# A decoder layer in two parts: the order of the second query product and the first scores on TensorE

## The diff under test

In step 6 of both lists `xq.1` stands ahead of `scores.0` instead of behind it. `xq` is a step of TensorE alone; `scores` is one of TensorE and VectorE; the order of VectorE, ScalarE and GpSimd's steps among themselves is what it was.

```diff
@@ SCHEDULE
-        pT.6.0 pT.6.1 keys xq.0 norm.7 qe.0 ys.3 pT.6.2 scores.0 xq.1 qe.1 y.3 gate.2 exps.0.0 ga.2 exps.0.1 split.3
+        pT.6.0 pT.6.1 keys xq.0 norm.7 qe.0 ys.3 pT.6.2 xq.1 scores.0 qe.1 y.3 gate.2 exps.0.0 ga.2 exps.0.1 split.3
@@ FILL
-        pT.6.0 pT.6.1 xq.0 qe.0 gate.1 norm.7 ys.3 x2T.3 ga.1 pT.6.2 keys scores.0 xq.1 qe.1 y.3 gate.2 exps.0.0 ga.2 exps.0.1 split.3
+        pT.6.0 pT.6.1 xq.0 qe.0 gate.1 norm.7 ys.3 x2T.3 ga.1 pT.6.2 keys xq.1 scores.0 qe.1 y.3 gate.2 exps.0.0 ga.2 exps.0.1 split.3
```

## The program it belongs to

```python
def reference(x, ctx, mask, ...):                 # x: 4 x 2048 x 512, ctx: 4 x 154 x 512
    x = layernorm(x + causal_attention(x))        # one head, ALiBi
    # cross attention: 16 heads of 32, 154 keys
    v = (ctx @ Wv.T).reshape(N, -1, 16, 32); k = (ctx @ Wk.T).reshape(N, -1, 16, 32)
    q = (x @ Wq.T).reshape(N, Sq, 16, 32)
    scores = where(mask == 0, -1e20, einsum('nqhd,nkhd->nhqk', q, k))
    attn = softmax(scores / sqrt(32))
    x = layernorm(x + einsum('nhqk,nkhd->nqhd', attn, v).reshape(N, Sq, 512) @ Wo.T)
    # mixture of 8 experts, inner width 32, two chosen for each row
    x = layernorm(x + ffn(x))                     # (stands for V + the weighted experts, V = x @ Wv.T + bv)
    return x
```

## The kernel as it stood

| what | value |
|---|---|
| time, median of 3 runs | 2635.81 us (2633.16 to 2636.9) |
| the profiled execution, its own time | 2635.54 us |
| its span in the profile | 2634.0 us |
| TensorE matmul busy | 2499.5 us (95%) |
| TensorE weight load busy | 2010.4 us (76%) |
| VectorE busy | 1372.1 us (52%) |
| ScalarE busy | 1195.7 us (45%) |
| GpSimd busy | 806.3 us (31%) |
| mean granted clock of TensorE | 0.985 |

### Profiler output for the unedited kernel

How to read it: one execution, slowest core, us unless ns; L and a number is a source line. 1 busy time by engine, 2 the same in 40 slices (tenths; PEclk the granted TensorE clock), 3 DMA queues, 4 the chain that set the end, 5 groups by cost and what they waited for, 6 DMA issues and landing times.

```text
span 2634.0 us, 47285 instructions
## 1 busy us (share of the span) xinstructions
PE 2499.5 (95%) x14760; PEld 2010.4 (76%) x14760; DVE 1372.1 (52%) x4751; ACT 1195.7 (45%) x3491; POOL 806.3 (31%) x1288
## 2 busy tenths in 40 slices
PE   8999999999999999999768999999999999999997
PEld 4788878888788887888546777777777777777775
DVE  1443435443454335443345666655666655666654
ACT  1222223222222222221277766667666667666652
POOL 2121111221122112211213444444444444444444
PEclk9999999999999999999879999999999999999999
DMA  4331123211231113211612323122323123223101
GB/s 147 111 94 53 49 64 105 72 49 56 79 104 59 44 53 109 76 50 47 167 39 63 75 64 74 43 65 70 73 64 74 39 68 70 66 71 74 38 26 39
DMA packets 129242, 183.32 MB, mean 70 GB/s; under 512 B 11490, under 2 KB 80227, under 8 KB 129124
## 3 DMA queue, kind: packets, MB, share of 16 engines
q1 hardware_dynamic: 102308, 93.80, 14.5%
q0 software_dynamic: 26816, 87.94, 10.3%
HBM read 110.56 MB, written 71.14 MB: 69 GB/s over the span
## 4 chain that ended last, share of the span: by engine, by line
PE 40%; ACT 5%; DVE 3%; issue 2%; POOL 1%; DMA 0%; ACTq 0%; DVEq 0%; POOLq 0%
PE p_mmp L56 9%; PE p_mmp L58 8%; PE p_mmp L57 8%; PE p_trp L1177 3%; ACT post_probs L1286 3%; PE p_mmp L1201 3%; PE p_mmp L1199 2%; PE p_scores L1164 2%; PE p_trp L1134 2%; DVE post_probs L1369 1%; PE p_trp L1188 1%; PE p_trp L1181 1%; ACT post_hT_hi L1253 1%; ACT post_qT L1302 1%; DVE post_hT_lo L1348 1%
## 5 line engine op out<-in xcount | busy, mean ns | idle before, releaser
L1286 ACT ACTIVATE post_probs<-post_probs,post_shift 128x154 f32<-128x154 f32 x1024 | 418.3, 412 | 120.2 <-DVE post_shift L1372 113.3
L591 ACT ACTIVATE attn_pT_hi<-a_trp 128x512 fp32r<-128x512 f32 (+3 forms) x160 | 85.0, 532 | 563.4 <-PE a_trp L520 563.4
L1369 DVE CUSTOM_DVE_ANT_0 post_probs<-p_scores,post_mask_row 128x154 f32<-128x154 f32 x1024 | 254.2, 316 | 71.7 <-PE p_scores L1164 66.2
L56 PE MATMUL scores<-attn_xT_hi,attn_qT_lo 128*128 128x512 f32 (+3 forms) x640 | 229.6, 359 | 9.4 <-issue 5.0
L58 PE MATMUL scores<-attn_xT_hi,attn_qT_hi 128*128 128x512 f32 (+3 forms) x640 | 229.6, 359 | 0.0
L57 PE MATMUL scores<-attn_xT_lo,attn_qT_hi 128*128 128x512 f32 (+3 forms) x640 | 229.2, 358 | 0.0
L56 PE MATMUL a_mmp<-attn_v_hi,attn_pT_lo 128*128 128x512 f32 x544 | 221.1, 407 | 1.8 <-DVE attn_pT_lo L665 1.8
L58 PE MATMUL a_mmp<-attn_v_hi,attn_pT_hi 128*128 128x512 f32 x544 | 213.1, 392 | 0.0
L57 PE MATMUL a_mmp<-attn_v_lo,attn_pT_hi 128*128 128x512 f32 x544 | 212.4, 390 | 0.0
L673 DVE CUSTOM_DVE_ANT_0 attn_probs<-scores,attn_alibi 128x512 f32<-128x512 f32 (+3 forms) x160 | 97.8, 611 | 191.9 <-PE scores L58 186.5
L1286 ACT ACTIVATION_READ_ACCUMULATOR post_probs<-post_probs,post_shift 128x1 f32 x1024 | 192.7, 188 | 0.0
(11 more groups left out here) (244 smaller groups left out, 6444.9 us busy)
## 6 DMA issues: line engine op xcount, KB each, us to landing
attn_x_in<-xT_tiles_in SPq DMA_DIRECT2D x64, 256.0 KB, 2.8
attn_res<-x_rows_in POOLq DMA_DIRECT2D x64, 256.0 KB, 3.0
x<-attn_res POOLq DMA_DIRECT2D x64, 256.0 KB, 2.3
x1T_hi<-attn_x1T_hi POOLq DMA_DIRECT2D x64, 256.0 KB, 2.8
x1T_lo<-attn_x1T_lo POOLq DMA_DIRECT2D x64, 256.0 KB, 3.1
post_x1T_hi<-x1T_hi SPq DMA_DIRECT2D x64, 256.0 KB, 5.0
post_x1T_lo<-x1T_lo SPq DMA_DIRECT2D x64, 256.0 KB, 7.3
post_x_res<-x SPq DMA_DIRECT2D x64, 256.0 KB, 2.7
```

The lines of the kernel that those rows point to most:

```text
L56: pe.matmul(out, ll, rh, start=start, stop=False, skip_group_check=skip)
L591: act.activation(pT[m % 2][0][:, 0:w], trp[bank_of("tr", kind, key)][:, 0:w], ACT.Copy) \
L1286: act.activation(head, head, ACT.Exp, bias=shift[:, at % 2, j:j + 1], scale=float(DH) ** -0.5, accum_out=row_sum[:, at % 2, j:j + 1]).then ...
L1369: dve.tensor_tensor_reduce(probs[n % 2][:, j, :], scores[:, j % 4, at:at + CTX], mask_row[:], 1.0, CUT, ALU.add, ALU.max, row_max[:, j:j + ...
```

## Timing with the edit

The kernel now needs 1.1% more time.

| | before | after |
|---|---|---|
| time, median | 2635.19 us (2633.16 to 2636.9, 4 runs) | 2663.53 us (2661.37 to 2666.49, 4 runs) |
| ratio | | 1.0111, 95% interval 1.0099 to 1.0123 |
| the profiled execution, its own time | 2635.54 us | 2661.37 us |
| its span | 2634.0 us | 2659.8 us |
| TensorE matmul busy | 2499.5 us | 2512.1 us |

The change makes the kernel 28 us slower. TensorE executes the same 14760 matmuls and is busy 12.6 us longer: waits alone cannot do that.

A forecast was written before the change was run, and what follows sets the result against it. The prediction took TensorE and ScalarE both to bound the changed stretch, with ScalarE's chain setting TensorE's time at the end transposes. 13 to 15 groups times 0.9 to 1.0 us, 12 to 15 us, gave 2648 us, range 2639 to 2654.

The forecast's parts named there:

- the waits that it named: TensorE's end transposes wait for the bank ScalarE's copy frees, 0.34 us, growing to about 2 us; ScalarE's exponentials wait for VectorE's shift.
- The reorder covers TensorE's pause of 0.59 us, with 0.16 us of issue behind it, ahead of the first scores.: Ahead of the next group's first scores, the second query product covers the wait for ScalarE's query copy; TensorE gains 0.75 us.
- ScalarE's exponentials start 1.0 us later, held by VectorE's shift.: At the group's first exponentials, the shift is ready near 1600.6, so ScalarE begins near 1600.7 instead of 1599.73.
- TensorE goes on by just that delay later, and nothing behind takes it back.: Behind the end transposes, TensorE goes on 1.0 us later each group; being busy nearly throughout, it recovers nothing.
- the forecast sum: Loss over the groups with this place: 13 to 15 times 0.9 to 1.0 us, 12 to 15 us.
- The gain of 0.75 us only lengthens that wait, to about 2 us.: At TensorE's end transposes, the gain only lengthens the 0.34 us wait for ScalarE's bank copy, to about 2 us.

## Review

### Why the prediction was right in its direction and wrong in its size

The prediction said: slower, because ScalarE and not TensorE sets the time behind the change; 2648 us, 12 to 15 us more, in a range of 2639 to 2654. The change cost 28 us (2635.2 to 2663.5, ratio 1.0111, 1.0099 to 1.0123). Its direction and the waits that it named held; its sum lacked a term as large as the one it had.

**The main cause.** The first scores of the next group start later on TensorE, so ScalarE's first exponentials start 0.77 us later. TensorE, which also comes earlier, stands still for 1.75 us instead of 0.34 us until ScalarE has freed a transpose bank. That costs 0.8 us in each group directly, and behind the longer standstill the granted clock falls from 2.4 to 1.2 GHz in most groups, which costs another 1.5 us where it happens. In the profiled execution twelve groups took 21.5 us more, which is 12 x 0.79 us and 8 x 1.52 us. With ScalarE held up by a needless copy of 1.33 us right ahead of those exponentials, the order of before showed a loss of the same size: 2663.8 us, ratio 1.0107 (1.0090 to 1.0124).

Point by point:

- *The reorder covers TensorE's pause of 0.59 us, with 0.16 us of issue behind it, ahead of the first scores.* It does; no such wait is left, and from these transposes to the product behind the scores TensorE takes 3.89 us (1599.87 to 1603.76) where it took 4.65 (1594.00 to 1598.65): 0.76 us less, for 0.75 reckoned. The split of that sum was luck, since the 0.16 us of issue stands behind the scores in the new order too. The gain was worth nothing while ScalarE set the time, for it went into the longer wait.
- *ScalarE's exponentials start 1.0 us later, held by VectorE's shift.* VectorE's shift does hold them, but the delay was 0.77 us. Two estimates were each a little high: the scores came 2.96 us behind the first query copy, where 3.1 was reckoned, and ScalarE starts 0.04 us behind the end of the shift, where 0.1 was reckoned. With half of VectorE's mask work on these scores left out, the changed order was back at 2637.8 us, ratio 1.0008 (0.9998 to 1.0018): the start of the exponentials, not TensorE's order, carries the loss.
- *TensorE goes on by just that delay later, and nothing behind takes it back.* Right: groups without a fall took 80.1 us for 79.3. With ScalarE held up by a needless copy of 1.33 us in the old order a group took 80.5 us. Fifteen such groups are 12 us, the lower end of the forecast sum. With the standstill filled by spare matmuls, so that the clock stayed up, the changed kernel took 2646.3 us beside 2637.2 us before, ratio 1.0030 (1.0016 to 1.0044): some 9 us, with an interval of 4 to 12.
- *The gain of 0.75 us only lengthens that wait, to about 2 us.* This is the step that failed, by the word "only". The wait came to 1.75 us, near the forecast, but TensorE was not merely late: its clock fell behind the standstill in eight of twelve groups. TensorE's busy time rose by 12.6 us with the same instructions. The prediction put the clock at nothing and gave no reason. With the standstill filled, the clock stayed at 1.00 and most of that loss was gone. A warning, though no price, stood in the profile before:

```profile
1300.00:1400.00 100.00, 76.10 (x480) 51.45 (x480) 45.34 (x245) 66.65 (x238) 23.64 (x50) 0.84 0.26 67
...
1500.00:1600.00 100.00, 97.03 (x644) 74.39 (x644) 61.35 (x269) 67.91 (x228) 42.70 (x67) 1.00 0.24 61
```

The columns are the stretch, its length, busy time and count of TensorE, weight loads, VectorE, ScalarE and GpSimd, the granted clock, DMA share and GB/s. The clock is 0.84 where the pipeline fills and TensorE has single waits of up to 5.1 us, and 1.00 in the steady loop, whose longest waits are 0.59 us.

The traces show behind which standstills the clock fell. It never did in the steady loop with a wait of 0.34 us at the end transposes (before) or of 0.90 us (half the mask work left out). It did in eight of twelve groups with 1.75 us and, in the kernel with ScalarE held up, behind three of twelve waits of 1.54 us. With ScalarE's copies of the transposed tiles moved ahead of the exponentials TensorE stood still 2.14 us at another place, and the clock fell in ten of eleven groups in the changed order and in six of eleven in the old one. The Trainium skill ("TensorE: Matmul & The Clock Gate", section "HAM oscillation — how this bites in real kernels") tells of a loop whose wait in each iteration brings the throttle back, so that each iteration starts at the lower clock. This trace agrees in kind, with 1.5 us lost each time, though in two groups of three and not in all. The waits of that loop are put there at some 3 to 5 us, and here 1.75 us was enough.

That the same standstill brings a fall in one group and none in the next is shown; what decides it was not tried. The covered pause of 0.59 us may have a part, as the two orders with the same 2.14 us differ. The same page of the Trainium skill (section "What's actually happening") says that the monitor runs freely and does not start anew with the kernel, so that the place of a transition depends on where in its window the work lies. The trace fits that, but does not show it: groups of the changed kernel have the same waits (1.75 or 1.76 us) and differ only in the clock and the time it costs. It would also fit that the runs of the changed kernel spread from 2661.4 us at a mean clock of 0.980 to 2666.5 us at 0.975.

One expectation about the mechanism missed as well. Moving ScalarE's copies ahead of the exponentials was meant to free TensorE from ScalarE; the changed order then took 2671.3 us and the old one 2670.5. The late exponentials reach TensorE a second time: VectorE takes the reciprocal of their sums before it masks the second scores, whose exponentials stand ahead of the copy that frees the next transpose bank. TensorE waited there for 2.14 us. A wait in the profile names the last holder, not the only chain with that length.

### What to carry to other kernels

Ahead of a reorder on the busiest engine, ask which engine's next start depends on the step that is moved back, and follow that start to the place where the busy engine waits for it. A wait that is covered at one place and comes back longer at another is not neutral: waits of 0.59 and 0.34 us left the clock of TensorE up, and behind one of 1.75 us it fell in most groups. Where such a standstill can't be removed, filling it is worth a try: seven needless matmuls in each full group took the changed kernel from a ratio of 1.011 to one of 1.003, though not below the order of before.

### What the runs showed of the hardware

A standstill of TensorE of 1.54 to 2.15 us in an otherwise full loop (busy 77 of some 80 us) was followed by the lower clock for about 3 us in some groups and not in others; one of 0.90 us or less never was, in the groups of the steady loop. Each fall cost 1.5 us: a group of the changed kernel had TensorE busy for 78.8 us instead of 77.3 us, with the same instructions.
